# Results of early expert tiles kept in DRAM and added after the gathers and between the experts of the tail

**Profiler page.** How to read it: one execution, slowest core, us unless ns; L and a number is a source line. 1 busy time by engine, 2 the same in 40 slices (tenths; PEclk the granted TensorE clock), 3 DMA queues, 4 the chain that set the end, 5 groups by cost and what they waited for, 6 DMA issues and landing times.

```text
span 1020.4 us, 19439 instructions
## 1 busy us (share of the span) xinstructions
PE 836.7 (82%) x4834; PEld 720.7 (71%) x4835; DVE 507.6 (50%) x1798; ACT 323.1 (32%) x744; POOL 556.8 (55%) x586
## 2 busy tenths in 40 slices
PE   4887899778676876759999799898269999999995
PEld 2444677667465665648888688787269899899994
DVE  4674345687888777765455344444212322222221
ACT  2443222244432534213222122122023333333431
POOL 4452777777777676577777777773221211121211
PEclk9999999998997898789999999999579999999997
DMA  8877633333434243274666566666224352524221
GB/s 293 356 324 287 212 115 104 107 105 101 131 103 129 88 129 94 84 270 139 193 192 213 177 189 206 181 203 212 76 62 114 72 162 45 191 36 119 36 37 21
DMA packets 57491, 150.75 MB, mean 148 GB/s; under 512 B 11495, under 2 KB 34535, under 8 KB 49416
## 3 DMA queue, kind: packets, MB, share of 16 engines
q0 software_dynamic: 29120, 65.45, 24.9%
q1 hardware_dynamic: 22336, 44.64, 12.3%
q10 hardware_dynamic: 5960, 39.80, 10.3%
HBM read 105.70 MB, written 44.15 MB: 147 GB/s over the span
## 4 chain that ended last, share of the span: by engine, by line
PE 42%; DVE 17%; POOL 15%; issue 12%; DMA 5%; DVEq 5%; ACT 1%; ACTq 1%; SPq 1%; POOLq 0%
PE banks L1076 13%; PE banks L1068 12%; POOL ys L532 11%; PE banks L869 6%; PE banks L827 4%; DMA out<-scratch,toki 3%; DVE oh L1289 2%; PE banks L894 2%; POOL expert_rows L512 2%; DVE scratch L1383 2%; DVE scratch L1357 2%; POOL out L522 1%; DVEq L1275 1%; DMA ln2b<-in_vecs 1%; PE banks L817 1%
## 5 line engine op out<-in xcount | busy, mean ns | idle before, releaser
L532 POOL DMA_INDIRECT ys<-rel_messages,idx x392 | 376.9, 962 | 139.7 <-issue 129.4
L750 ACT ACTIVATE ys<-banks,eb1T 128x128 f32<-128x128 f32 x432 | 155.4, 367 | 362.7 <-PE banks L1068 338.2
L869 PE MATMUL banks<-ys,oh 128*128 128x256 f32 x784 | 205.6, 409 | 52.8 <-DVE oh L1289 52.8
L869 PEld LDWEIGHTS banks<-ys,oh 128*128 128x128 f32 x784 | 152.7, 204 | 86.2 <-issue 66.7
L580 POOL DMA_INDIRECT out<-scratch,toki x34 | 52.6, 1548 | 211.8 <-DVEq L1748 205.4
L1289 DVE TENSOR_SCALAR oh<-iota,dstf,ew 128x128 f32 x392 | 110.6, 359 | 38.3 <-issue 11.6
L1068 PE MATMUL banks<-ys,xnT 128*128 128x128 f32 x896 | 111.9, 284 | 7.7 <-ACT ys L750 6.4
L1068 PEld LDWEIGHTS banks<-ys,xnT 128*128 128x128 f32 x896 | 109.0, 199 | 10.8 <-ACT ys L750 7.7
L1068 PE MATMUL banks<-ys,xn 128*128 128x128 f32 x832 | 100.0, 277 | 6.5 <-ACT ys L750 6.5
L1068 PEld LDWEIGHTS banks<-ys,xn 128*128 128x128 f32 x832 | 96.9, 192 | 8.9 <-ACT ys L750 8.0
L1076 PE MATMUL banks<-xnT,ys 128*128 128x256 f32 x448 | 101.3, 379 | 0.0
(11 more groups left out here) (218 smaller groups left out, 930.9 us busy)
## 6 DMA issues: line engine op xcount, KB each, us to landing
rel_messages<-ys SPq DMA_DIRECT2D x24, 1024.0 KB, 4.5
xnT<-in_ew ACTq DMA_DIRECT2D x18, 1024.0 KB, 6.7
xn<-in_ew ACTq DMA_DIRECT2D x18, 1024.0 KB
ys<-expert_rows SPq DMA_DIRECT2D x56, 132.0 KB, 2.6
ys<-rel_messages,idx POOLq DMA_INDIRECT x392
out<-acc SPq DMA_DIRECT2D x5, 640.0 KB, 3.6
acc<-in_x SPq DMA_DIRECT2D x1, 1280.0 KB, 14.8
expert_rows<-padrows SPq DMA_DIRECT2D x9, 132.0 KB, 1.7
```

The lines of the kernel that those rows point to most:

```text
L532: pool.indirect_dma_start(out=ring[:, q % SL, j, :], out_offset=None, in_=y_dram[:, :], in_offset=bass.IndirectOffsetOnAxis(ap=idx[:, c:c ...
L750: act.activation(h[:, m, :], up_banks[m % UB][:, m // UB * P:m // UB * P + P], ACT.Gelu, bias=eb1T[:, bass.ds(e, 1), m:m + 1].rearrange("p ...
L869: mm = pe.matmul(banks[:, bass.ds(p % 2, 1), 0:C], oh[:, k % 2, j, :], ring[:, slot, j, :] if isinstance(slot, int) else ring[:, bass.ds(s ...
```

**Starting point.**

- time, median of 3 runs: 1020.17 us (1019.88 to 1021.36)
- profiled execution: 1022.15 us, span 1020.4 us
- busy PE, POOL, DVE, ACT: 836.7, 556.8, 507.6, 323.1 us
- gathers (L532): 392, 376.9 us busy, mean 962 ns
- adds of early tiles (L522): 20, 32.3 us busy, mean 1616 ns
- early scatters (L512): 40, 40.1 us busy, mean 1002 ns
- adds of the tail (L580): 34, 52.6 us busy, mean 1548 ns
- chain that ended last, by engine: PE 42%, DVE 17%, POOL 15%, issue 12%, DMA 5%

**Reference program.**

```python
xn = layernorm(x)
# gnn: per relation r, agg_r[dst] += w_e * xn[src]; block-diagonal matmul with W_r; sum over r
# mix: linear attention over all nodes + layer norm + 2-layer MLP + layer norm
x = x + gnn(xn, W, src, dst, edge_type_8, edge_weight) + mix(xn)
xf = layernorm(x)
top_w, top_i = top_k(xf @ Wg + bg, 2); top_w = softmax(top_w)
for e in range(8):
    h = gelu(xf @ W1[e] + b1[e])
    out = out + w_dense[:, e:e + 1] * (h @ W2[e] + b2[e])
return x + out
```

**Change tried.** ScalarE stores the results of the first 18 early tiles to DRAM (128 KB each) as they are made; VectorE waits for that store, no longer for the add, before it reuses a result buffer. The adds of these tiles leave the stream of gathers. The stored results are loaded back, in three pieces, into slots of the ring that the last groups have freed. GpSimd issues the ten scatters of the last early dispatch behind the last gather, then ten of the stored adds, each waiting for the landing of the one before; then the late dispatch; then the adds of the last two early tiles straight from their buffers; and one stored add ahead of each of the tail's 8 experts. VectorE waits for the two direct adds before the tail's first tile. The edge groups of each step are the same two as before (first_group(n) is 58 + 2n), the stash holds 18 tiles, and its pieces become loadable at steps 16, 17 and 18. GpSimd's loop over the experts in the tail is unrolled.

```diff
 BLK = 2
 RB = 3
 VT = 2
 KG = -(-NT // 2)
 ROUNDS = -(-NT // 2)
 EARLY = KG + RB * (ROUNDS + 2)
-STEPS = (NG - EARLY) // BLK
+EDGE_STEPS = 20
+POST = 0
+STEPS = EDGE_STEPS + POST
...
+def first_group(n):
+    return EARLY + (NG - EARLY) * n // EDGE_STEPS
+def stashed(n):
+    return min(STASH, GT * max(0, first_group(n + 1) - (NG - SL)))
+STASH_STEPS = [n for n in range(EDGE_STEPS - 1) if stashed(n) > stashed(n - 1)]
...
@@ -73,8 +89,6 @@
 def sent_group(d):
     r = DISPATCH[d][1]
-    if r is None:
-        return EARLY + BLK * 6 + SL - 1
     return KG + RB * (r + 3) + (5 if d == LAST_D - 1 else SL + 1)
...
         ring = late.take(SL * GT * C).rearrange("p (s j c) -> p s j c", s=SL, j=GT)
+        stash = ring[:, 2:2 + -(-STASH // GT)].rearrange("p s j c -> p (s j) c")[:, 0:STASH]
         xin = late.take(ROW)
         xeT = late.take(CC * P).rearrange("p (c n) -> p c n", c=CC)
...
             sp.wait_ge(plan_ready, 1)
-            for n in range(STEPS):
+            def load_step(n):
+                if n == STEPS:
+                    return load_tile(PAD_ROW, STEPS, 0)
                 load_tile(sp.value_load(steprow[0:1, n // VT, n % VT:n % VT + 1], min_val=0, max_val=PAD_ROW), n, 0)
+            early_v = early_dram.rearrange("(n p) c -> p n c", p=P)
+            for n in range(EDGE_STEPS + 1):
+                load_step(n)
                 if n == 1:
                     store_group(LAST_D)
-            load_tile(PAD_ROW, STEPS, 0)
+                if n - 2 in STASH_STEPS:
+                    lo, hi = stashed(n - 3), stashed(n - 2)
+                    sp.wait_ge(down_made[0], n - 1 + ONE)
+                    for b in range(2):
+                        sp.wait_ge(early_stored[b], 16 * (hi // 2))
+                    sp.dma_start(stash[:, lo:hi], early_v[:, lo:hi]).then_inc(stash_loaded[STASH_STEPS.index(n - 2)], 16)
             cnt = sp.alloc_register("sp_count")
...
@@ -514,14 +548,22 @@
                             out_offset=bass.IndirectOffsetOnAxis(ap=sloti[:, d % 2, c, j:j + 1], axis=0),
                             in_=rows[:, d % 2, j, :], in_offset=None).then_inc(rows_sent, 16)
-            def add(n):
-                pool.wait_ge(result_ready[0], n + 1 + ONE)
-                if n:
-                    pool.wait_ge(added[0], 16 * n)
+            def add_early(n, rows_in, done):
                 pool.indirect_dma_start(
-                    out=out[:, :], out_offset=bass.IndirectOffsetOnAxis(ap=toki[:, n % 2:n % 2 + 1], axis=0),
-                    in_=yo[:, n % 2, :], in_offset=None, compute_op=ALU.add).then_inc(added[0], 16)
+                    out=out[:, :], out_offset=bass.IndirectOffsetOnAxis(ap=toki[:, 1 + n:2 + n], axis=0),
+                    in_=rows_in, in_offset=None, compute_op=ALU.add).then_inc(done, 16)
+            def add_stashed(k):
+                pool.wait_ge(stash_loaded[next(i for i, n in enumerate(STASH_STEPS) if k < stashed(n))], 16)
+                add_early(k, stash[:, k, :], added[0])
+                pool.wait_ge(added[0], 16 * (k + 1))
+            def add_direct(k):
+                pool.wait_ge(result_ready[0], k + 1 + ONE)
+                add_early(k, yo[:, k % 2, :], direct_added)
+                pool.wait_ge(direct_added, 16 * (k + 1 - STASH))
             for q in range(NG):
                 if q >= SL:
@@ -533,7 +575,7 @@
                         out=ring[:, q % SL, j, :], out_offset=None, in_=y_dram[:, :],
                         in_offset=bass.IndirectOffsetOnAxis(ap=idx[:, c:c + 1], axis=0))\
                         .then_inc(gathered[q % SL], 16)
-                for d in range(EARLY_D):
+                for d in range(LAST_D):
                     if q == sent_group(d):
                         scatter(d)
                 if q == window_group(LAST_D) + 3:
@@ -541,12 +583,10 @@
                 if q == EARLY:
                     pool.wait_ge(out_started, 32)
                     pool.wait_ge(out_stored, 16 * LAST_D)
-                n, r = divmod(q - EARLY - LEAD, BLK)
-                if n >= 0 and r == BLK - 1:
-                    add(n)
-            for n in range((NG - EARLY - LEAD) // BLK, STEPS - 1):
-                add(n)
+            scatter(LAST_D)
+            for k in range(STASH - X):
+                add_stashed(k)
             cnt = pool.alloc_register("pool_count")
             pool.load(cnt, latei[0:1, 0:1])
...
@@ -564,16 +604,17 @@
                 alone(pool)
                 pool.sem_inc(late_free, 1)
             pool.sem_inc(all_sent, 1)
-            add(STEPS - 1)
+            for k in range(STASH, STEPS):
+                add_direct(k)
             pool.wait_ge(out_ready, 1)
-            pool.wait_ge(added[0], 16 * STEPS)
             k = pool.alloc_register("pool_tile")
             pool.reg_mov(k, 0)
             pool.wait_ge(counts_ready, 3)
-            with pool.Fori(0, X) as e:
-                pool.load(cnt, tilesi[0:1, bass.ds(e, 1)])
-                with pool.Fori(0, pool.snap(cnt, min_val=1, max_val=NT)) as i:
+            for e in range(X):
+                add_stashed(STASH - X + e)
+                pool.load(cnt, tilesi[0:1, e:e + 1])
+                with pool.Fori(0, pool.snap(cnt, min_val=1, max_val=NT)):
                     n = pool.snap(k, min_val=0, max_val=X * NT)
                     pool.wait_ge(result_ready[1], n + (1 + ONE))
                     alone(pool)
...
-            for n in range(STEPS):
+            visited = {}
+            def store_result(n):
+                act.wait_ge(result_ready[0], n + 1 + ONE)
+                act.dma_start(early_dram[n * P:(n + 1) * P, :], yo[:, n % 2, :]).then_inc(early_stored[n % 2], 16)
+            def step(n):
                 v = n // VT
                 if n % VT == 0:
                     act.load(e_reg, visite[0:1, v:v + 1])
-                    e = act.snap(e_reg, min_val=0, max_val=X - 1)
-                gelus(e, n, 0)
+                    visited[v] = act.snap(e_reg, min_val=0, max_val=X - 1)
+                gelus(visited[v], n, 0)
                 if n == 1:
                     scale_rows(LAST_D)
                 if n == 2:
@@ -766,6 +813,8 @@
                     turned(LAST_D, 2, to=xfT_after)
                 if n == 4:
                     halved(LAST_D)
+                if 1 <= n <= STASH:
+                    store_result(n - 1)
                 if n % VT == VT - 1:
                     act.wait_ge(weights_used[v % 2], v // 2 + 1)
...
@@ -1096,14 +1146,15 @@
             pe.wait_ge(plan_ready, 1)
             turn(0, 0)
-            for n in range(STEPS):
+            def step(n):
                 v = n // VT
                 w1, w2 = ew_sets[v % 2]
                 if n % VT == 0:
                     pe.wait_ge(weights_loaded[v % 2], 32 * (v // 2 + 1))
-                q = EARLY + BLK * n
+                groups = range(first_group(n), first_group(n + 1)) if n < EDGE_STEPS else ()
                 up(n, w1, 0)
-                group(q)
+                for q in groups[:1]:
+                    group(q)
                 if n == 2:
                     rows_turn(LAST_D, 0)
                 if n == 3:
...
@@ -1628,8 +1682,8 @@
                 ch.link(dve.tensor_tensor(wsel[:, 0:2], same[:, :], meta[:, b, WT - C:WT - C + 2], ALU.mult))
                 ch.link(dve.tensor_tensor(wsel[:, 2:3], wsel[:, 0:1], wsel[:, 1:2], ALU.add))
-            def result(ch, e, b, y, seg):
-                ch.link(dve.tensor_copy(toki[:, y:y + 1], meta[:, b, TOK - C:TOK - C + 1]))
+            def result(ch, e, b, y, n, seg):
+                ch.link(dve.tensor_copy(toki[:, 1 + n:2 + n], meta[:, b, TOK - C:TOK - C + 1]))
                 ch.link(dve.tensor_tensor(yt, down_bank[:, 0:C], eb2[:, bass.ds(e, 1), :].rearrange("p o c -> p (o c)"),
                                           ALU.add))
                 ch.link(dve.tensor_scalar(yo[:, y, :], yt, wsel[:, 2:3], None, ALU.mult))
@@ -1638,9 +1692,11 @@
             def early_result(n, e):
                 dve.wait_ge(down_made[0], n + (1 + ONE))
-                if n >= 2:
-                    dve.wait_ge(added[0], 16 * (n - 1))
-                result(ch_m, e, n % 2, n % 2, 0)
+                if n >= STASH + 2:
+                    dve.wait_ge(direct_added, 16 * (n - STASH - 1))
+                elif n >= 2:
+                    dve.wait_ge(early_stored[n % 2], 16 * (n // 2))
+                result(ch_m, e, n % 2, n % 2, n, 0)
             ch_m = Chain(dve, dve_m)
             dve.wait_ge(mix_done, NT)
@@ -1648,27 +1704,31 @@
             turned(0, 0)
             meta_kept(0, 0, 0)
             e_regs = (e_reg, dve.alloc_register("dve_expert_odd"))
-            e = None
-            for n in range(STEPS):
+            visited = {}
+            def step(n):
                 v = n // VT
                 if n % VT == 0:
                     dve.load(e_regs[v % 2], visite[0:1, v:v + 1])
-                last_e, e = e, dve.snap(e_regs[v % 2], min_val=0, max_val=X - 1) if n % VT == 0 else e
```

(40 more changed lines are left out.)

**Predicted.** GpSimd's back-to-back issue was taken to bound the gather stretch, then its serial adds the late dispatch and tail. The sum was 1020.2 + 6 (later dispatch) + 5 (direct adds), eight adds at 0: 1031 us, range 1020 to 1040.

**Effect.** Change in run time: +3.7%.

The changed kernel takes 1058.01 us (median of 4 runs, 1057.18 to 1058.72) against 1020.02 us: a ratio of 1.0366, 95% interval 1.0348 to 1.0385, slower by 38 us.

What follows compares the result with a forecast made beforehand.

Steps and rivals of the forecast that it cites:

- What bounds the gather stretch: Gather stretch: GpSimd's back-to-back issue starves TensorE; moving adds and scatters frees 43 us, edge work ends some 14 us earlier.
- Ten adds ahead of the late dispatch: Behind the last gather, 13 us of scatters and ten adds at 4.7 us hold GpSimd until 715; dispatch 6 us later.
- Two direct adds ahead of the tail: Before the tail's first tile, VectorE waits for two direct adds run one after the other: 5 us more.
- Eight adds between the experts: In the tail, they mostly fit idle time, holding tiles only beside weight loads: 0 to 6 us together, taken as 0.
- The strongest way to the other side: Gathers end at 650, ten adds take 4.2 us each, dispatch 5 us earlier, direct adds partly overlap: 1017 us; faster 0.15.

**Why the prediction was wrong.**

The direction was right, 1031 us was forecast with a range of 1020 to 1040, and 1058.0 was measured, 38 us more than before. In the spans of the two profiled executions, which the figures below divide, it is 35.5 us. The step that failed is one term of the sum: the adds between the experts of the tail, which were put at nothing and cost 23.6 us.

- **What bounds the gather stretch.** The prediction said that GpSimd, issuing gathers, adds and scatters back to back, starves TensorE there, and that TensorE can use only part of the 43 us freed, ending its edge work some 14 us earlier. The gathers ended 41 us earlier (652.4 against 693.4), TensorE's last step 16.2 us earlier (680.9 against 697.1). With all eighteen stored adds left out, and VectorE's wait for the two direct adds moved to where it first writes a result in the tail, the kernel took 1007.0 us, 14.8 us less than before, and the late dispatch started 15.5 us earlier. This step was right.
- **Ten adds ahead of the late dispatch.** It said that 13 us of scatters and ten adds at 4.7 us each keep GpSimd until about 715, so that the late dispatch starts 6 us later than before although VectorE is ready early. It started at 717.4, 8.0 us later; the adds took 50.8 us from the first to that start instead of the 47 forecast. Eight rounds took about 4.1 us and two took 9.1 and 8.9: both stood beside weight loads of the last steps, the first also beside 1 MB of stored results on their way back. That the start missed by only 2.4 us is in part luck, as the gathers had ended 2.6 us before the forecast 655. Without the ten adds the dispatch started at 694.6 us and the kernel took 1032.7 us.
- **Two direct adds ahead of the tail.** It said 5 us, as VectorE waits for both before the first tile. The traces show 4.4 us more between the start of the late dispatch and the tail's first add, and 5.5 us less again in a kernel whose VectorE waits for the direct adds only where it first writes a result in the tail. The times of that kernel alone (1054.0 us, 1049.4 to 1061.5) are too scattered to show it.
- **Eight adds between the experts: the step that failed.** It said that they mostly fit the idle time of a tile's period and can hold the next tile only where they meet weight loads, for 0 to 6 us together, and took 0. The place and the condition were named rightly; the size was not. They cost 23.6 us, the largest share of the loss: with them alone left out the kernel took 1035.3 us and the tail 248.0 us, as long as before. In the middle of an expert there is such idle time: an add started every 7.25 us and GpSimd waited 5.7 us of them for VectorE. But seven of the eight adds stand at the boundaries between experts, and six of these seven boundaries carry 2 MB of weight loads issued when the expert ends. At the first of them the tile's own add took 7.4 us until the next could be issued, instead of 4.8 with the loads cut; that had used up the period before the stored add came with another 5.2 us, 3.9 of them its landing. There 12.6 us passed from one tile's add to the next, where the kernel before, with a slow landing there too (8.0 us), needed 10.3; and behind the late add, since the token numbers wait for it, came the tile's load and its turn on TensorE. Where an expert has only two tiles, the delayed load of a tile fell into the next weight loads and took 6.5 and 6.1 us instead of 2.0. From the first add of one expert to the first of the next, all this cost between 2.2 and 4.4 us each time. With the tail's weight loads cut from 2 MB to 160 KB the same eight adds cost 2.2 us (252.6 against 250.4), all of it at the last boundary, behind which a single tile ends the program. It is the weight loads in the same stretch that make them dear, not their number.
- **What the stall cost on top.** At the first boundary TensorE stood still for 1.9 us, its granted clock fell from 1.00, the upper of its two levels (2.4 GHz), to 0.68 over the 5.4 us behind, a mix of both levels (the lower is 1.2 GHz), and 16 matmuls took 5.14 us instead of 3.47. Over the tail its matmuls were busy 8.4 us longer, a third of the 23.6. The prediction priced no such loss.
- **The strongest way to the other side,** ten adds at 4.2 us and a gain of 3 us in all, did not happen: the gathers ended at 652.4 and not at 650, the ten rounds took 5.1 us on average because two of them met weight loads, and the direct adds were not hidden.

The main cause of the measured outcome: accumulating DMAs that had shared GpSimd's queue with gathers, without waiting on the path, became serial round trips at three places where everything waits for them, 8.0 us net of the gain ahead of the late dispatch, 4.4 ahead of the tail, and, the most, 23.6 at the boundaries between experts, where they meet the weight loads. The Trainium skill, "DMA: Bandwidth & Descriptors", section "Issuing engines are not separate DMA queues", says that DMAs of all issuing engines end up on the same 16 DMA engines and interleave. The trace agrees with it: at the first boundary an add from GpSimd landed after 6.5 us beside ScalarE's weight loads, and with these loads cut every add of the tail landed after 3.6 to 3.9 us. The same page of the Trainium skill, section "Anatomy of one DMA — SWDGE (gpsimd) path", puts a DMA's fixed cost at about 2.0 us, most of it the write's receipt; an estimate by it is that an add waits some 2 us behind the issue of the one before. In quiet the trace shows 2.4 to 2.6 us behind 1.55 of issue, somewhat more.

What stays open: whether the eight adds would be free elsewhere within an expert, away from the loads, was not tried. How much of the 23.6 us comes from slow adds and how much from the slow loads of tiles is not separated, since cutting the weight loads removes both. Nor was it measured how the gain of the edge steps divides between the moved adds and the moved scatters.

**What to carry to other kernels.**

An operation that needs another's landing has two prices: its issue, while it stands in a stream of other work, and its whole round trip, once it stands by itself ahead of something that waits. Moving it out of a busy queue pays only if the new place has room for the round trip. Read the room from the stretch where it will stand, not from the average period: a boundary at which weights are loaded already has its slack taken by slower landings.

**What the runs showed of the hardware.**

- An accumulating indirect DMA of 128 rows of 1 KB had landed 3.6 to 3.9 us after its issue began in quiet, and after 6.0 to 6.8 us beside 2 MB of weight loads at four boundaries of the tail (8.0 at one in the kernel before). Of ten such adds in a row, seven were followed by the next after 3.9 to 4.1 us, and two after 9.1 and 8.9 us.
- A load of one tile (132 KB) took 2.0 us at the first boundary and 6.5 us where it was issued 2.7 us behind 2 MB of weight loads.
- Stalls of TensorE of 1.9, 4.7, 4.4 and 2.3 us at four places of the tail were followed by stretches of 5.4 to 6.7 us at a granted clock of 0.68, 0.55, 0.78 and 0.73, that is, partly at the lower of its two levels (1.2 GHz); before the first of them and behind them it was 1.00 (2.4 GHz). At the first place 16 matmuls took 1.7 us more than elsewhere. In the tail with the loads cut TensorE never waited for a tile's load, and the granted clock of that stretch was 1.00.
- The loads themselves cost the tail nothing that could be seen: with them cut and no stored adds it was 250.4 us, with them whole 248.0.
